# In-tile counts by VectorE from PSUM, a folded output projection, and overlapped node groups in a graph network kernel

## The diff under test

Three parts.

Edge stage: the same-bucket products go into PSUM alone. VectorE reads each 128x128 part there, compares it with 1.5, multiplies it with a triangle of ones, and sums along the row in one instruction; the eight sums of a group are added to the place later. The start of the bank by a product, the Relu and the products with ones go. TensorE's second half of same-bucket products moves behind the edge product, and `hot_line` has four buffers instead of two.

Node stages and attention's last stage: VectorE prepares group i + 1 ahead of finishing group i; the prepared tiles and the result bank have two buffers, and ScalarE takes the roots of group i - 1 among the copies of group i.

Attention's last stage: Wv and Wo of each head are multiplied once at the start, and one product with Wvo takes the place of two.

```diff
 edges_and_ranks, TensorE
-                    wait(pe, earlier_ready, 2 * v + half)
-                    pe.matmul(equal_ps[:], s["ident_b"][:], s["not_earlier"][:].unsqueeze(1).broadcast_to([P, 4, P]), start=True, stop=False, skip_group_check=True)
+                    wait(pe, counted, 2 * v + half)
                     for t in range(4):
-                        hot = hot_line[r % 2][:, half * 4 + t, :]
-                        ins = pe.matmul(equal_ps[:, t, :], hot, hot, start=False, stop=(t == 3), skip_group_check=True)
+                        hot = hot_line[r % 4][:, half * 4 + t, :]
+                        ins = pe.matmul(equal_ps[:, t, :], hot, hot, start=True, stop=True)
                     ins.then_inc(equal_ready, 1)
...
                     for t in range(J):
-                        pe.matmul(found_ps[:, t], hot_line[r % 2][0:HI, t, :], parts[r % 2][:, t], start=True, stop=False, skip_group_check=True)
-                        ins = pe.matmul(found_ps[:, t, 1, :], earlier[r % 2][:, t, :], s["ones_b"][:], start=False, stop=True, skip_group_check=True)
+                        ins = pe.matmul(found_ps[:, t], hot_line[r % 4][0:HI, t, :], parts[r % 2][:, t], start=True, stop=True)
...
                         pair_up(*v, 0)
                         count(*v)
                         flip(*v)
+                    for v in lagged(u, r, turn, 1, TILE_GROUPS):
+                        multiply(*v)
+                    for v in lagged(u, r, turn, 0, TILE_GROUPS):
                         pair_up(*v, 1)
                     for v in lagged(u, r, turn, 1, TILE_GROUPS):
-                        multiply(*v)
                         find(*v)
 VectorE
-                    wait(dve, found_ready, v - 1)
+                    wait(dve, found_ready, v - 3)
...
-                    c.inc(dve.tensor_scalar(place[:, 0, :], place_f[:], 1.0 / UNIT, None, ALU.mult))
+                    dve.wait_ge(counted, 2 * v + 2)
+                    c.inc(dve.scalar_tensor_tensor(place[:, 0, :], place_f[:], 1.0 / UNIT, before_in_tile[r % 2][:], ALU.mult, ALU.add))
...
+                def count_earlier(v, r, turn, half):
+                    dve.wait_ge(equal_ready, 2 * v + half + 1)
+                    for t in range(4):
+                        ins = dve.scalar_tensor_tensor(same[:, t, :], equal_ps[:, t, :], 1.5, s["earlier"][:], ALU.is_gt, ALU.mult,
+                                                       accum_out=before_in_tile[r % 2][:, half * 4 + t:half * 4 + t + 1])
+                    ins.then_inc(counted, 1)
...
                     for v in lagged(u, r, turn, 2, TILE_GROUPS):
                         places(*v)
+                    for v in lagged(u, r, turn, 0, TILE_GROUPS):
+                        count_earlier(*v, 0)
                     for v in lagged(u, r, turn, -1, TILE_GROUPS):
                         hots(*v)
                     for v in lagged(u, r, turn, 0, TILE_GROUPS):
                         split(*v)
                     for v in lagged(u, r, turn, -1, PAIR_GROUPS):
                         compare(*v)
+                    for v in lagged(u, r, turn, 0, TILE_GROUPS):
+                        count_earlier(*v, 1)
                     for v in lagged(u, r, turn, 1, PAIR_GROUPS):
                         add(*v)
 ScalarE
-                def keep_earlier(v, r, turn, half):
-                    act.wait_ge(equal_ready, 2 * v + half + 1)
-                    act.activation(earlier[r % 2][:, half * 4:half * 4 + 4, :], equal_ps[:], ACT.Relu, bias=s["minus_one"][:, 0:1]).then_inc(earlier_ready, 1)
```

```diff
 nodes
+                def run(i, k, n):
+                    if not (known(i) and i == LAST):
+                        join(i + 1, 1 - k)
+                    post(i, k)
+
+                join(0, 0)
+                in_pairs(run)(dve)
...
                     pe.wait_ge(act_ready, act_base + (i * (1 + hidden) + hidden) * 2 + 2)
+                    if not (known(i) and i < 2):
+                        pe.wait_ge(step, step_base + (i - 2) * POST + 1)
...
                             ins.then_inc(act_ready, 1)
-                    for r in range(norms):
-                        norm_root(act, s, stat, roots, i * norms + r)
+                        if n < norms:
+                            root(i - 1, n)
 attention_out, TensorE
+                def project(i, k, t):
+                    pe.wait_ge(uT_ready, i * NG + t + 1)
+                    for h in range(HEADS):
+                        ins = pe.matmul(y_ps[k][:, t, :], uT[t % 2][:, h].rearrange("k b n -> k (b n)"), s["Wvo"][:, h, :], start=(h == 0), stop=(h == HEADS - 1))
+                    return ins
...
+                    for t in range(NG):
+                        flip(i, k, t)
+                        if t:
+                            project(i, k, t - 1)
+                    project(i, k, NG - 1).then_inc(y_ready, 1)
 attention_out, ScalarE
+                        act.activation(uT[t % 2][:].rearrange("k h b n -> k b h n"), flipped[t % 2][:], ACT.Copy).then_inc(uT_ready, 1)
+                        if t == 2 and not (known(i) and i == 0):
+                            norm_root(act, s, stat, roots, i - 1)
```

More of the change, by code:

```diff
@@ L562, in load_shared @@
         bias_row = [tmp(f"bias_row{k}", [BIAS_ROWS, D]) for k in range(BIAS_ROWS)]
-        turned = [tmp(f"turned{i}", [D, HEADS, D + 1]) for i in range(2)]
+        Wv = tmp("Wv", [D + 1, HEADS * D])
+        Wo = tmp("Wo", [D, HEADS, D])
+        turned = [tmp(f"turned{i}", [D, HEADS, D + 1]) for i in range(3)]
         last = N - (NT - 1) * P
@@ L612, in _ @@
                     load(s["rows"][:, i, :], a[w].unsqueeze(0).broadcast_to([P, D]))
[L613 to L616, removed]
+                for w, to in (("q", s["Wq"]), ("k", s["Wk"]), ("v", Wv)):
+                    load(to[0:D, :], a["L3_gnn_W" + w])
+                    load(to[D:D + 1, :], a["L3_gnn_b" + w].unsqueeze(0))
+                load(Wo[:], a["L3_gnn_Wo"].rearrange("(h d) f -> d h f", d=D))
                 load(s["influence"][:, 0:NT - 1], a["node_vec"][0:(NT - 1) * P].rearrange("(t p) -> p t", p=P), allow_slow_non_contiguous=True)
@@ L877, in edges_and_ranks @@
         line = pair("line", [HL, J * P], BF16)
-        hot_line = pair("hot_line", [HL, J, P], F16)
+        hot_line = [sb(f"hot_line{k}", [HL, J, P], F16) for k in range(4)]
         hot_hi = [sb(f"hot_hi{k}", [P, J, HI], BF16) for k in range(4)]
@@ L1432, in norm_root, with in_pairs, all_of @@
     act.activation(stat[:, 3, :], stat[:, 2, :], ACT.Sqrt, bias=s["ln_eps"][:, 0:1], scale=1.0 / D).then_inc(roots.given.sem, 1)
+def in_pairs(run):
+    def all_of(eng):
+        for i in (0, 1):
+            run(i, i, 0)
+        with eng.Fori(1, NGROUPS // 2 - 1) as n:
+            for k in (0, 1):
+                run(n * 2 + k, k, n)
+        for i in (NGROUPS - 2, NGROUPS - 1):
+            run(i, i % 2, i // 2)
+    return all_of
 def nodes(nc, name, s, kind, rows_out, H=None):
@@ L1456, in nodes @@
         dense = [ps(f"dense{n}", [P, 2, 512]) for n in range(hidden)]
-        y_ps = ps("y", [P, NG, D])
+        y_ps = [ps(f"y{k}", [P, NG, D]) for k in range(2)]
         v = sb("v", [P, NG, D])
@@ L1474, in _, with join @@
             def _(dve):
-                with dve.Fori(0, NGROUPS) as i:
-                    c = Count(step, step_base + i * STEPS)
+                def join(i, k):
+                    c = Count(join_step, join_base + i * JOIN)
                     tiles = bass.ds(i * NG, NG)
+                    if not (known(i) and i == 0):
+                        dve.wait_ge(join_step, join_base + i * JOIN)
                     if kind == "mlp":
-                        c.inc(dve.tensor_copy(joined[:, :, 0:D], s["X"][:, tiles, :]))
-                        c.inc(dve.tensor_copy(joined[:, :, D:], s["acc"][:, tiles, 0:D]))
+                        c.inc(dve.tensor_copy(joined[k][:, :, 0:D], s["X"][:, tiles, :]))
+                        c.inc(dve.tensor_copy(joined[k][:, :, D:], s["acc"][:, tiles, 0:D]))
                     else:
@@ L1484, in _, with post @@
                         c.inc(dve.reciprocal(count[:], count[:]))
+                        c.inc(dve.tensor_copy(joined[k][:, :, D:], (s["X"] if kind == "sage1" else H)[:, tiles, :]))
                         c.wait(dve)
-                        c.inc(dve.tensor_tensor(joined[:, :, 0:D], s["acc"][:, tiles, 0:D], count[:].unsqueeze(2).broadcast_to([P, NG, D]), ALU.mult))
-                        c.inc(dve.tensor_copy(joined[:, :, D:], (s["X"] if kind == "sage1" else H)[:, tiles, :]))
+                        c.inc(dve.tensor_tensor(joined[k][:, :, 0:D], s["acc"][:, tiles, 0:D], count[:].unsqueeze(2).broadcast_to([P, NG, D]), ALU.mult))
+                    assert c.n == JOIN, c.n
+                def post(i, k):
+                    c = Count(step, step_base + i * POST)
+                    tiles = bass.ds(i * NG, NG)
+                    if not (known(i) and i == 0):
+                        dve.wait_ge(step, step_base + i * POST)
```

(142 more changed lines are left out.)

74 lines of the change are left out of this document (31 added, 43 removed).

## The computation

```python
x = _layernorm(x + _L0_gnn_ref(x, edge_index, edge_attr_64, ...))   # segment_sum of edge_attr by dst, MLP 128-128-64, layer norm
x = _layernorm(x + _L1_gnn_ref(x, edge_index, ...))                 # two SAGE convolutions
x = _layernorm(x + _L2_gnn_ref(x, edge_index, edge_attr_64, batch0, ...))
x = _layernorm(x + _L3_gnn_ref(x, node_vec, src, dst, ...))         # attention over the edges of each src
...
# one SAGE convolution
agg = summed / jnp.maximum(cnt, 1.0)[:, None]
return agg @ W_l.T + b_l + h @ W_r.T
...
# the attention's end
attn = ex / (s[src] + 1e-10)
out = jax.ops.segment_sum(V[tgt] * attn[:, :, None], src, num_segments=N)
return out.reshape(N, H * D) @ Wo + bo
```

## Baseline

| what | before |
|---|---|
| time | 14294.7 us (14268.67 to 14398.83) |
| the profiled execution's own time | 14416.46 us |
| its span in the trace | 14414.7 us |
| busy, share of the span | PE 62%, PEld 53%, DVE 38%, ACT 16%, POOL 61% |
| edge stage, 1080 to 2160 us | PE 1072.03 us busy, DVE 464.71, ACT 249.57, POOL 753.40; clock 0.50 |
| first node stage | about 3290 to 3660 us |
| second and third node stage | about 5790 to 5980 us, and 8190 to 8390 us |
| attention's last stage | about 13795 to 14414 us |
| in it, 13800 to 14414 us | PE 507.8 us busy, DVE 91.3, ACT 141.9; clock 0.50 |

### Its profile

How to read it: one execution, slowest core, us unless ns; L and a number is a source line. 1 busy time by engine, 2 the same in 40 slices (tenths; PEclk the granted TensorE clock), 3 DMA queues, 4 the chain that set the end, 5 groups by cost and what they waited for, 6 DMA issues and landing times. The chain is left out here.

```text
span 14414.7 us, 186297 instructions
## 1 busy us (share of the span) xinstructions
PE 8980.5 (62%) x45227; PEld 7636.9 (53%) x45228; DVE 5505.4 (38%) x17369; ACT 2367.6 (16%) x5759; POOL 8779.3 (61%) x9110
## 2 busy tenths in 40 slices
PE   5499999994333333533333456666656777777688
PEld 3377777773333333433333445555544767776677
DVE  3344444444322222322222333333354555555411
ACT  0022222222000000000000011111101444444322
POOL 0066667660677777377777457777723777777600
PEclk9855555556555555555555555555556777778655
DMA  0222122120111111111111112222212222222600
GB/s 7 35 52 52 51 52 52 50 51 10 24 26 26 26 26 26 20 26 26 26 26 26 19 44 51 50 50 51 50 31 56 53 53 53 53 53 53 42 7 5
DMA packets 832717, 536.47 MB, mean 37 GB/s; under 512 B 512698, under 2 KB 654312, under 8 KB 830827
## 3 DMA queue, kind: packets, MB, share of 16 engines
q0 software_dynamic: 279040, 233.47, 10.9%
q1 hardware_dynamic: 552954, 295.63, 7.8%
HBM read 439.75 MB, written 88.35 MB: 37 GB/s over the span
## 5 line engine op out<-in xcount | busy, mean ns | idle before, releaser
L1884 POOL DMA_INDIRECT att_got<-rows,att_idx x2064 | 1965.3, 952 | 596.3 <-issue 546.5
L938 POOL DMA_INDIRECT src_table<-l_row_window,l_at x1664 | 1817.7, 1092 | 816.2 <-issue 519.5
L1254 POOL DMA_INDIRECT l_got<-rows,l_window x1664 | 1673.5, 1006 | 503.8 <-issue 503.0
L1254 POOL DMA_INDIRECT l1a_ring<-rows,l1a_window x1664 | 1619.7, 973 | 503.9 <-issue 502.1
L1254 POOL DMA_INDIRECT l1b_ring<-rows,l1b_window x1664 | 1618.2, 972 | 503.8 <-issue 501.4
L1300 PE MATMUL l1a_total<-l1a_ring,l1a_onehot 128*128 x3520 | 807.4, 421 | 1391.7 <-DMA l1a_ring<-rows,l1a_window 1388.1
L1300 PE MATMUL l1b_total<-l1b_ring,l1b_onehot 128*128 x3520 | 807.4, 421 | 1380.5 <-DMA l1b_ring<-rows,l1b_window 1376.6
L1300 PEld LDWEIGHTS l1a_total<-l1a_ring,l1a_onehot 128*128 128x128 f32 x3520 | 767.2, 330 | 1431.9 <-issue 1431.9
L1300 PEld LDWEIGHTS l1b_total<-l1b_ring,l1b_onehot 128*128 128x128 f32 x3520 | 767.2, 330 | 1420.7 <-issue 1420.7
L1915 PE MATMUL att_flipped<-ident,att_got 128*97 128x128 f32 x2064 | 447.0, 354 | 703.7 <-DMA att_got<-rows,att_idx 665.7
L1024 PE MATMUL l_total<-l_ring,l_onehot 128*128 x3520 | 803.9, 423 | 3.4 <-DVE acc L1089 2.8
(11 more groups left out here) (387 smaller groups left out, 15702.0 us busy)
## 6 DMA issues: line engine op xcount, KB each, us to landing
att_Tt<-T SPq DMA_DIRECT2D x2064, 32.5 KB
ea<-l_made SPq DMA_DIRECT2D x208, 256.0 KB
l_attr<-ea SPq DMA_DIRECT2D x208, 256.0 KB, 2.6
l_ring<-in_edge_attr_dram SPq DMA_DIRECT2D x207, 256.0 KB
att_got<-rows,att_idx POOLq DMA_INDIRECT x2064
src_table<-l_row_window,l_at POOLq DMA_INDIRECT x1664
l1a_ring<-rows,l1a_window POOLq DMA_INDIRECT x1664, 2.5
l1b_ring<-rows,l1b_window POOLq DMA_INDIRECT x1664, 2.5
```

The source lines that it names most:

```text
L938: pool.indirect_dma_start(src_table, bass.IndirectOffsetOnAxis(ap=at[r % 2][:, t:t + 1], axis=0), row_window[r // HALF][:, r % HALF * J + ...
L1254: pool.indirect_dma_start(to(r)[:, t, 0:D], None, rows, bass.IndirectOffsetOnAxis(ap=at, axis=0)).then_inc(arrived[r % GB], 16)
L1884: pool.indirect_dma_start(got[k][:, t, 0:D], None, rows, bass.IndirectOffsetOnAxis(ap=idx[k][:, t:t + 1], axis=0)).then_inc(gathered[k], 16)
```

## Expected

GpSimd was to bind the edge stage, TensorE and ScalarE steps with two roots the first node stage. Savings of 230 (edge) + 195 (node) + 265 (attention's last stage) = 690 us gave 13605 us, 13450 to 13770 in 8 cases of 10.

## On the chip

Run time went down by 6.2%.

| | before | after |
|---|---|---|
| time, median | 14309.8 us (14268.67 to 14398.83, 4 runs) | 13427.68 us (13425.1 to 13434.66, 4 runs) |
| ratio, 95% interval | | 0.9376 [0.9331, 0.9422] |
| span of the profiled execution | 14414.7 us | 13432.6 us |
| busy shares PE / DVE / ACT / POOL | 62 / 38 / 16 / 61% | 60 / 43 / 15 / 66% |

The kernel became 882 us faster. The median of before counts one run more than the three given ahead of the prediction. The executions also came closer together: 10 us apart instead of 130.

What follows compares the result with a forecast made beforehand.

Steps and rivals of the forecast that it cites:

- Edge stage, forecast -230 us: Edge stage: TensorE loses work, GpSimd then binds at 11.1 us; a group takes 11.4 us, 1.1 us less, 230 us in all.
- one term mis-sized: Edge stage: eight scatters of 1093 ns with 2.4 us of issue between them make GpSimd's 11.1 us a group.
- 0.35 forecast: Edge stage: VectorE gains eight operations on 128 PSUM columns, estimated at 0.35 us each, 2.8 us a group.
- Node stages, forecast -195 us: Three node stages: joining the next group ahead hides VectorE's tail behind TensorE; 370 to 280 us, others 45 and 60 less.
- the bound: First node stage: falls from 370 to 280 us, held by its four TensorE and ScalarE steps and two roots.
- Attention's last stage, forecast -265 us: Attention's last stage, 620 us long: one of three equal products goes and 111.3 us of waiting is hidden; 265 us less.
- the forecast's own sum: Attention's last stage: two thirds of the remaining 508 us of busy time is 340 us; with filling 355 us.
- The forecast of 355 us: Attention's last stage after the change: 340 us of busy time, 355 us with filling.
- The strongest way to end slower: Edge stage: VectorE's counts wait behind older scatters, TensorE for counts; 16 us a group, kernel 14560 us; chance 2%.

## Looking back

### Why the prediction was right in direction and too small in size

The kernel was forecast at 13605 us (13450 to 13770) and took 13428. The main cause of the measured gain is that attention's last stage and the node stages no longer run one group at a time; the last stage also has one product less, and TensorE's granted clock in it rose from 0.50 to 0.97. With the last stage alone put back the kernel took 13805 us, with the node stages alone put back 13713 us, so they give 378 and 286 us of the 882. What is left is 218 us by this subtraction. The edge stage's own stretch became 185 us shorter in the traces; it was not put back alone, and the other 33 us lie within the spread of the kernel before, 130 us.

- Edge stage, forecast -230 us, -185 us in the traces from first to last scatter: right in mechanism, with one term mis-sized. TensorE's load fell and GpSimd took over, as forecast, at 11.6 us a group instead of 11.4. The scatter was taken as unchanged at 1093 ns and took 1139 ns, 8 x 46 ns = 0.4 us a group. The traces put this on one scatter in each group, the one that overlaps VectorE's one-hot compare: the scatters over 1.2 us ended 0.83 to 0.85 us after the compare's end in 209 of 210 cases, and the change made the compare start some 0.4 us later within them. VectorE's counts took 0.36 us each against 0.35 forecast.
- Node stages, forecast -195 us, measured -286 us. The step that failed is the bound: the first stage was held to be limited by its TensorE and ScalarE steps and two roots at 20 us a group. With groups overlapped it took 13.7 us (178 us between the first and the last of 14 groups). TensorE's and ScalarE's work added up to only 12 us of it (114.56 and 51.62 us busy in 190 us). VectorE worked 10.2 us a group, the most of any engine, and waited 2.7 us for TensorE's result. In the second stage the clock helped as well: the same 392 product records were busy 88.0 us at a clock of 0.53 and 56.1 us at 0.82.
- Attention's last stage, forecast -265 us, measured -378 us: the step that failed most. Two things in it. It was read as 620 us long; it is 669 us in that trace, since its first group had been left out. By the forecast's own sum that is worth 17 us (two thirds of 669 - 111, and 15 for filling, make 387 us, so -282 us). The larger one is that its products were priced at 1.2 GHz after the change as before. At that level the new stage would have taken about 14 x 23.5 + 8.4 = 337 us by estimate, from the slow groups (23.5 us of work) of the kernel with the folded product and the waits kept, and the 8.4 us from TensorE's end to the end of the kernel before; it took 181 us at a clock of 0.97. The forecast of 355 us was thus a fair one for a clock that didn't stay.
- Why the clock came up: before, TensorE stood still for 8 us in each group, waiting for VectorE. With the groups overlapped and both products kept, the kernel took 13566 us and the clock of the stage was 0.96; with the folded product and the waits kept, 13627 us and 0.63. Useless products put into the waits of the kernel before, with nothing saved, made it 128 us faster (14148 against 14276 us), at a clock of 0.88, where the stage unfilled had 0.50 in one profiled execution and 0.63 in another. The Trainium skill says the same in "TensorE: Matmul & The Clock Gate", section "HAM oscillation — how this bites in real kernels": a kernel whose TensorE waits between bursts falls back to the low clock again and again. Here the traces agree, with the same eight records at 1.04 us ahead of a wait of 8.08 us and 1.92 us behind it. The waits aren't the whole of it: ten of the 14 groups of useless products took 7.3 to 8.7 us instead of 5.89 though TensorE had nothing to wait for in them.
- The two gains of the last stage: against 13805 us with the stage as before, the folded product alone gives 179 us, the overlap alone 240 us, and both 378 us.
- The strongest way to end slower was that VectorE waits for older scatters, in order, and so holds its counts, TensorE and GpSimd back in the edge stage. The waits came, 169.8 us in 600 for VectorE and 72.7 us for TensorE, but not the cost: GpSimd waited 13.7 us for places, and VectorE was waiting for GpSimd's scatters, the limit of the stage.

### What to carry to other kernels

A wait on TensorE like the 8 us here, repeated in each group, is to be priced twice: once as idle time, and once as the share of the following work that then runs at 1.2 GHz. Look at the granted clock of the stage, not of the kernel, and ask of a change that hides such waits what the stage would take at the other level. A cheap test, before anything is rebuilt, is to fill the wait with products that nobody reads: where that makes the kernel faster, as by 128 us here, the clock is a cost. Cut a stage at its first and last instruction before taking a sum from it. And look at single instructions behind a mean: 1093 ns for a scatter was seven of 0.96 us and a long one, and the long one changed.

### What the runs showed of the hardware

- A busy TensorE isn't always at 2.4 GHz. In the edge stage it was 99% busy at 0.50 (595.38 of 600 us), and in seven of the 14 groups of the last stage, with the folded product and the waits kept, uninterrupted work of 23.5 us stayed at the low level. Windows over the edge stage of the kernel before:

```profile
1500.00:2100.00 600.00, 595.38 (x3102) 435.16 (x3101) 256.74 (x906) 139.29 (x288) 417.23 (x388) 0.50 0.20 52
```

- Which groups get the high clock can change from one execution to the next: the same last stage took 668 us at 0.50 in the trace of the kernel before and 551 us at 0.63 in the kernel with the other stages changed. This goes with most of the spread of the times: 120 us with the old stage, 10 us with the new one. With the folded product alone, and the same waits, it was 15 us. What decides it was not found.
- 2.4 GHz doesn't halve these products. Eight records of the sequence with both products stood 1.90 us apart at 1.2 GHz and 1.02 us at 2.4 GHz. In the folded sequence the flips, unchanged in shape, stood 1.71 us and 0.88 us ahead of the next product; so the same flip is cheaper beside other neighbours. No run shows why.
- A scatter issued by GpSimd took 0.96 us, and 2.1 to 2.5 us for most of those that overlapped VectorE's compare of 128x1024 f32 elements, which took 1.21 us. In each of the two traces 209 of the 210 scatters over 1.2 us ended 0.83 to 0.85 us after such a compare ended. No run changed the order to test it.
- A sum along the row in VectorE's count costs a second record: 281 ns for the count of 128x128 f32 elements from PSUM, and 77 ns to read the sum.
